# Four PSUM banks for the scores and two for the transposed scores, in place of three and three

## The chip, the cores and the metric

The kernel runs on one core of one Trainium2 chip. The core has five engines, each with its own instruction queue that runs in a fixed order: TensorE (PE in the rows; PEld is its weight load), VectorE (DVE), ScalarE (ACT), GpSimd (POOL) and SyncE (SP), which only starts transfers here. They wait for each other through semaphores. Matmul results land in PSUM, which has eight banks of 512 float32 values for each of 128 partitions. The metric is the device time of one execution, in microseconds (us); less is better.

## The reference, cut to what matters

Eight sequences of 512 tokens with 128 features pass a pre-norm transformer layer: attention with 16 heads of 8 features, then a mixture of eight experts with the two best chosen for each token.

```python
# x: (8, 512, 128), H = 16 heads, hd = 8
def attn(x):
    Q, K, V = (split_heads(x @ W.T + b) for W, b in ((Wq, bq), (Wk, bk), (Wv, bv)))
    scores = einsum('bhqd,bhkd->bhqk', Q, K) / sqrt(hd)
    out = einsum('bhqk,bhkd->bhqd', softmax(scores), V)
    return merge_heads(out) @ Wo.T + bo

def ffn(t):                     # E = 8 experts, F = 512
    logits = t @ Wr.T + br
    top_v, top_i = top_k(logits, 2)
    router_w = scatter(top_i, softmax(top_v))
    h = relu(einsum('bsd,efd->bsef', t, W1) + b1)
    o = einsum('bsef,edf->bsed', h, W2) + b2
    return layer_norm(t + einsum('bsed,bse->bsd', o, router_w)) * gamma + beta

x = x + attn(layernorm(x))
x = x + ffn(layernorm(x))
```

## The kernel before, in words

The kernel has two stages. The first does the attention of all eight batches and sends each token's row to the regions of its two experts in DRAM; the second runs the experts over these rows, 256 rows at a time, and sums the results. The change touches the first stage alone.

The first stage is one long row of beats, numbered T from -18 to 150, written out by hand for every engine. A beat treats one tile of 128 queries of one sequence against one group of four heads; a group of four heads takes four beats (one for each tile of 128 tokens) and a batch sixteen. For each of the four heads g of a beat, TensorE makes two products:

- the scores S (L807): 128 queries by 512 keys, into a bank of `s_psum`. VectorE reduces them to the negated maximum of each query (L641). A bank is free again when its reduction is done (semaphore `max_done`).
- the transposed scores ST (L822), six beats later, when the maxima of a whole group have been turned and written into extra rows of the operands, so that the products come out already shifted: 128 keys by 512 queries, into a bank of `st_psum`. ScalarE takes their exponential into `pt` (L545). A bank is free again when its exponential is done (`exp_done`).

Eight beats after the scores the value products (L892, `values`) multiply `pt` with the values, for the four heads side by side, and accumulate over the four tiles of keys.

So the two kinds of banks are rings. With S_BANKS and ST_BANKS the waits on TensorE are:

```python
pe.wait_ge(max_done, k - S_BANKS + 1)      # L806, ahead of score product k
pe.wait_ge(exp_done, k - ST_BANKS + 1)     # L821, ahead of transposed score product k
```

TensorE's order in a beat is S0, ST0, S1, ST1, then the beat's side tasks, then S2, ST2, S3, ST3, then the values. The side tasks share one PSUM bank (`side_psum`); each waits until the one before it has been taken out. By the place of the beat in its batch (T mod 16) they are: the turn of the maxima SHIFT at 0, 4, 8, 12 (L844, one short transpose), the turn of the attention output TURN at 1, 5, 9, 13 (L848), the turn of the normalised input XT at 2 (L852), the projections K at 3 and Q at 6 (L854), the values V at 7 and the output projection O at 11 (L828), the output's turn OT at 10, X2T at 14 (L865), the router's LOGITS at 15 (L871), and, after the values of the beat at 3, the counts of tokens by expert (L875). In the first batch the tasks of a batch before it are missing, in the last those for a batch after it.

ScalarE's order in a beat is (every fourth beat) the copy of the value sums (L537), then the exponentials of the four heads, with the copies of side tasks between or behind them; at T mod 16 = 0 it also normalises the next batch (L563, four instructions) behind its exponentials, at 13 and 14 the second normalisation (L574, L580, L581). VectorE's order is the four reductions, then its share of the side tasks and of the routing. GpSimd does the small steps of normalisation and placement and starts eight indirect transfers for each batch (L489) that send the rows.

In the beats 2 to 5, before the first transposed scores, the expert weights are turned on TensorE (L925), four sets to a beat, through the same ring of banks as the transposed scores (`weights_bank`, L290). ScalarE copies each set out (L588), and for the first eight sets VectorE then subtracts that copy from the bank to keep the rest that the copy's rounding lost (L712). TensorE turns set n when set n - ST_BANKS is through both (L921, L922).

After beat 127 no scores are left, and in the beats 128 to 133 TensorE makes transposed scores and values alone.

Of the kernel before, what the change touches and what calls it, by code (L numbers as in the profile page):

```python
# [54 lines left out]
FIRST_BEAT = -18  # L55
LAST_BEAT = GROUPS * (B - 1) + 38
PLACE_STEPS = 1 + TILES + 5
S_BANKS = 3
ST_BANKS = 3
PT_SLOTS = 4  # L60
KQ_LOADS = 2 * 4 + 1
PARTS = ((0, 0, 1), (0, 1, 0))
# [105 lines left out]
def attention(nc, x, Wq, bq, Wk, bk, Wv, bv, Wo, bo, Wr, br, W1, b1, W2, beta, kept, sent, parts):  # L168
    xres, ident, fill = kept.xres, kept.ident, kept.fill
    with ExitStack() as ctx:  # L170
# [6 lines left out]
        def psum(name, banks=1):  # L177
            return ctx.enter_context(nc.psum_tensor(name, [P, banks, 512], F32))
# [70 lines left out]

        s_psum = psum("s_psum", S_BANKS)  # L250
        st_psum = psum("st_psum", ST_BANKS)
        pv_psum = psum("pv_psum")
# [35 lines left out]
        def weights_bank(n):  # L288

            return st_psum[:, n % ST_BANKS]  # L290

# [207 lines left out]
        def _(act):  # L499
# [31 lines left out]
            def beat(T):  # L531
# [7 lines left out]
                for g in range(4):  # L539
                    if n is not None:  # L540
                        k = 4 * n + g
                        act.wait_ge(st_made, k + 1)
                        if n >= PT_SLOTS and g == 0:
                            act.wait_ge(pv_made, n - PT_SLOTS + 1)
                        nc.scalar.activation(pt[:, n % PT_SLOTS, g, :], st_psum[:, k % ST_BANKS, :], ACT.Exp,  # L545
                                             scale=SCALE).then_inc(exp_done, 1)
# [54 lines left out]
        def _(dve):  # L601
# [32 lines left out]
            def maxima(T, g):  # L634
                n = scores_of(T)
                if n is None:
# [3 lines left out]
                at = 4 * g + n % 4  # L640
                nc.vector.tensor_reduce(mneg[:, (n // 4) % 2, at:at + 1], s_psum[:, k % S_BANKS, :], AX_X, ALU.max,  # L641
                                        negate=True).then_inc(max_done, 1)
# [136 lines left out]
        def _(pe):  # L779
# [18 lines left out]
            def scores(T, g):  # L798
# [4 lines left out]
                if n % 4 == 0 and g == 0:  # L803
                    pe.wait_ge(kq_in[c], 16 * KQ_LOADS * (b + 1))
                if k >= S_BANKS:
                    pe.wait_ge(max_done, k - S_BANKS + 1)  # L806
                mm(s_psum[:, k % S_BANKS, :], qs[:, c, P * (n % 4):P * (n % 4) + P], ks[:, c, g, :],  # L807
                   start=True, stop=True).then_inc(s_made, 1)

            def scores_t(T, g):  # L810
# [6 lines left out]
                if k == 0:  # L817
                    pe.wait_ge(w_high, 2 * E)
                    pe.wait_ge(w_low, E)
                if k >= ST_BANKS:  # L820
                    pe.wait_ge(exp_done, k - ST_BANKS + 1)  # L821
                mm(st_psum[:, k % ST_BANKS, :], ks[:, c, g, P * (n % 4):P * (n % 4) + P], qs[:, c, :],  # L822
                   start=True, stop=True).then_inc(st_made, 1)
# [442 lines left out]
```

## Time and profile before

| | |
|---|---|
| timed runs | 805.07, 807.39, 807.94 us; median 807.39 us |
| profiled execution | 803.33 us, span 800.6 us from its first to its last instruction |
| TensorE busy | 632.7 us (79% of the span) |
| VectorE busy | 497.3 us (62%) |
| ScalarE busy | 452.0 us (56%) |
| GpSimd busy | 257.0 us (32%) |
| score products (L807) | 512, from 28.8 to 537.0 us |
| transposed score products (L822) | 512, from 67.7 to 553.3 us |

The busy shares are means over stages with different limits: the beats fill the time from some 28 to 560 us, the experts come from some 600 us on. A matmul's row begins when the product enters the array and its end is modelled; a product of 512 columns follows the one before it after 0.23 us where nothing holds it up and the clock is full, although its own row is 0.39 us long, so that rows of successive products overlap. Where a product had to wait, its own row begins with its weight load.

### The profile page before, as it was taken

Reading aid. Unit: us, or ns where it says so; the run is one execution under the profiler, and the core shown is the slowest. Engines: PE = TensorE matmul, PEld = TensorE weight load, DVE = VectorE, ACT = ScalarE, POOL = GpSimd, SP = SyncE. Lnnn points to the kernel's source line nnn. Section 1 sums busy time; section 2 is a strip of 40 time slices with the busy share of each in tenths; the row PEclk is TensorE's granted clock in tenths of the full one; section 3 lists DMA queues with packets and bytes.
Section 4 is the critical chain, followed back from the end, with each engine's and each line's share of the span. In section 5 each row is a group of like instructions: output and inputs, shape, how many; then the busy total and the mean of one; then the engine's idle time right before and its main releaser. Section 6 shows DMA issues by size and latency. Waiting matters only on the chain. (4 is left out here: it accounts for less than half of the span.)

```text
span 800.6 us, 13372 instructions
## 1 busy us (share of the span) xinstructions
PE 632.7 (79%) x3718; PEld 398.9 (50%) x3718; DVE 497.3 (62%) x1319; ACT 452.0 (56%) x945; POOL 257.0 (32%) x462
## 2 busy tenths in 40 slices
PE   4068999998998998999899899898209998999300
PEld 2045555554554554555454455453109888888200
DVE  3088887885885886787588578671203444444483
ACT  4036777875875785686586576686104444444142
POOL 6010010223123115024022211313434555555486
PEclk9999999999998999899899899999658999999755
DMA  1492122023122114012202310100032222222352
GB/s 43 141 303 86 42 61 81 23 61 94 36 61 88 35 28 127 22 42 82 66 23 66 96 29 23 47 1 15 16 100 70 62 65 62 67 61 62 107 161 69
DMA packets 54214, 54.45 MB, mean 68 GB/s; under 512 B 8286, under 2 KB 37514, under 8 KB 54164
## 3 DMA queue, kind: packets, MB, share of 16 engines
q1 hardware_dynamic: 48372, 44.19, 19.6%
q0 software_dynamic: 4416, 8.53, 3.0%
q10 hardware_dynamic: 1376, 1.13, 0.4%
q8 instruction: 23, 0.38, 0.2%
q14 instruction: 27, 0.22, 0.1%
HBM read 29.01 MB, written 24.81 MB: 67 GB/s over the span
## 5 line engine op out<-in xcount | busy, mean ns | idle before, releaser
L641 DVE TENSOR_REDUCE mneg<-s_psum 128x1 f32<-128x512 f32 x512 | 326.7, 685 | 105.7 <-PE s_psum L807 80.2
L545 ACT ACTIVATE pt<-st_psum 128x512 f32<-128x512 f32 x512 | 282.1, 596 | 109.0 <-PE st_psum L822 100.8
L807 PE MATMUL s_psum<-ks,qs 128*128 128x512 f32 x512 | 236.6, 467 | 34.5 <-DVE mneg L641 25.7
L822 PE MATMUL st_psum<-qs,ks 128*128 128x512 f32 x512 | 205.2, 405 | 1.5 <-ACT pt L545 0.9
L807 PEld LDWEIGHTS s_psum<-ks,qs 128*128 128x128 f32 x512 | 98.9, 194 | 162.8 <-DVE mneg L641 111.3
L892 PE MATMUL pv_psum<-pt,vst 128*16 128x512 f32 x1024 | 138.5, 615 | 0.0
L822 PEld LDWEIGHTS st_psum<-qs,ks 128*128 128x128 f32 x512 | 98.6, 193 | 22.5 <-ACT pt L545 8.9
L1116 ACT ACTIVATE hid<-h_psum,b1c 128x256 f32<-128x256 f32 x144 | 57.1, 472 | 67.4 <-PE h_psum L1232 63.5
L1066 POOL DMA_INDIRECT results<-res,goal_now x72 | 71.6, 994 | 37.8 <-issue 37.8
L1239 PE MATMUL y_psum<-w2t,hid 128*128 128x128 f32 x576 | 71.8, 279 | 0.0
L1239 PEld LDWEIGHTS y_psum<-w2t,hid 128*128 128x128 f32 x576 | 68.1, 194 | 0.4 <-ACT hid L1116 0.2
L489 POOL DMA_INDIRECT sent<-xrow,placeu x64 | 62.3, 973 | 18.4 <-issue 18.4
L460 POOL TENSOR_TENSOR vareps<-moments,eps 128x4 f32<-128x4 f32 x8 | 1.6, 200 | 162.6 <-DVE moments L724 162.6
L1165 DVE COPY goal_now<-goals 128x1 uint32 x72 | 11.1, 154 | 62.8 <-DMA results<-res,goal_now 54.4
L1230 PE MATMUL h_psum<-xh,w1h 128*128 128x256 f32 x144 | 44.1, 306 | 1.3 <-DVE xl L1141 1.2
L1218 PE MATMUL x_psum<-ident,lot 128*128 128x128 f32 x74 | 16.6, 308 | 34.2 <-DMA lot<-sent 34.0
L1232 PE MATMUL h_psum<-xh,w1l 128*128 128x256 f32 x144 | 41.1, 285 | 0.0
L1231 PE MATMUL h_psum<-xl,w1h 128*128 128x256 f32 x144 | 41.0, 285 | 0.0
L892 PEld LDWEIGHTS pv_psum<-pt,vst 128*16 128x16 f32 x1024 | 17.0, 95 | 43.2 <-issue 27.2
L378 POOL TENSOR_TENSOR vareps<-moments,eps 128x4 f32<-128x4 f32 x8 | 1.6, 201 | 102.0 <-DVE moments L611 102.0
L1108 ACT CAST xh<-x_psum 128x256 fp32r<-128x256 f32 x37 | 13.8, 372 | 35.0 <-PE x_psum L1218 34.6
L537 ACT COPY pvs<-pv_psum 128x512 f32<-128x512 f32 x32 | 18.8, 588 | 24.1 <-remote 12.0
(161 smaller groups left out, 694.2 us busy)
## 6 DMA issues: line engine op xcount, KB each, us to landing
parts<-high SPq DMA_DIRECT2D x32, 256.0 KB, 3.0
ks<-parts SPq DMA_DIRECT2D x128, 48.0 KB
qs<-parts SPq DMA_DIRECT2D x128, 48.0 KB
lot<-sent SPq DMA_DIRECT2D x37, 132.0 KB
parts<-low SPq DMA_DIRECT2D x16, 256.0 KB, 3.1
got<-results SPq DMA_DIRECT2D x16, 256.0 KB, 3.4
xres<-in_L_attn_x_dram SPq DMA_DIRECT2D x8, 256.0 KB, 6.6
pt<-in_L_ffn_W_dram SPq DMA_DIRECT2D x1, 2048.0 KB, 15.3
```

Of the source, the lines that this page charges most:

```text
L489: nc.gpsimd.indirect_dma_start(out=sent, out_offset=bass.IndirectOffsetOnAxis(ap=placeu[:, j, k:k + 1], axis=0), in_=xrow[:, k, j, :], in_ ...
L545: nc.scalar.activation(pt[:, n % PT_SLOTS, g, :], st_psum[:, k % ST_BANKS, :], ACT.Exp, scale=SCALE).then_inc(exp_done, 1)
L641: nc.vector.tensor_reduce(mneg[:, (n // 4) % 2, at:at + 1], s_psum[:, k % S_BANKS, :], AX_X, ALU.max, negate=True).then_inc(max_done, 1)
L807: mm(s_psum[:, k % S_BANKS, :], qs[:, c, P * (n % 4):P * (n % 4) + P], ks[:, c, g, :], start=True, stop=True).then_inc(s_made, 1)
L822: mm(st_psum[:, k % ST_BANKS, :], ks[:, c, g, P * (n % 4):P * (n % 4) + P], qs[:, c, :], start=True, stop=True).then_inc(st_made, 1)
L892: ins = mm(pv_psum[32 * g:32 * g + 16, 0, :], vst[:, b % 2, n % 4, 4 * (q % QUADS) + g, :], pt[:, n % PT_SLOTS, g, :], start=(n % 4 == 0), ...
L1066: nc.gpsimd.indirect_dma_start(out=results, out_offset=bass.IndirectOffsetOnAxis(ap=goal_now[:, h:h + 1], axis=0), in_=res[:, h, :], in_of ...
L1116: nc.scalar.activation(hid[:, f, :], h_psum[:, f, 0:SLOTS], ACT.Relu, bias=b1c[:, FC * e + f:FC * e + f + 1]).then_inc(relu_act, 1)
L1230: mm(dst, w1h[:, k, :], xh[:], start=True, stop=False)
L1231: mm(dst, w1h[:, k, :], xl[:], start=False, stop=False)
L1232: mm(dst, w1l[:, k, :], xh[:], start=False, stop=True).then_inc(h_made, 1)
L1239: ins = mm(y_psum[:, h, 0:D], hid[:, f, P * h:P * h + P], w2t[:, FC * e + f, :], start=(f == 0), stop=(f == FC - 1))
```

## The change

Two numbers change places for one bank. The score ring has four banks, so that score product k waits for the reduction of product k - 4 and not of k - 3; the ring of the transposed scores has two, so that transposed product k waits for the exponential of k - 2 and not of k - 3. The expert weights go through two banks as well: set n waits for set n - 2. PSUM stays full with eight banks (4 + 2 + 1 + 1). On every engine the instructions and their order stay the same.

```diff
 FIRST_BEAT = -18
 LAST_BEAT = GROUPS * (B - 1) + 38
 PLACE_STEPS = 1 + TILES + 5
-S_BANKS = 3
-ST_BANKS = 3
+S_BANKS = 4
+ST_BANKS = 2
 PT_SLOTS = 4
```

## Rows read from the trace of the kernel before

**Rows 1.** Waits of TensorE, whole span: total us, times, longest us.

```profile
PE s_psum L807 <- DVE mneg L641: 25.7, 9, 13.7
...
PE st_psum L822 <- ACT pt L545: 0.9, 4, 0.2
```

**Rows 2.** Waits of TensorE between 186 and 538 us.

```profile
PE s_psum L807 <- DVE mneg L641: 10.0, 5, 3.7
...
PE side_psum L875 <- DVE low L648: 2.4, 4, 0.6
```

**Rows 3.** Busy us by stretch (instructions) of PE, PEld, DVE, ACT, POOL; granted clock; DMA.

```profile
250.00:264.00 14.00, 10.90 (x45) 5.18 (x42) 5.92 (x11) 5.58 (x12) 2.46 (x3) 0.76 0.26 83
264.00:314.00 50.00, 48.94 (x274) 27.31 (x272) 42.36 (x103) 37.94 (x77) 13.44 (x28) 1.00 0.18 50
506.00:517.00 11.00, 8.15 (x47) 3.85 (x40) 5.47 (x11) 5.60 (x12) 3.52 (x4) 1.00 0.09 29
```

**Rows 4.** Timeline of beats 80 and 81: start us, us, instruction.

```profile
350.57 1.63 ACT L545 ACTIVATE pt<-st_psum 128x512 f32<-128x512 f32 x3
...
351.18 0.40 PE L822 MATMUL st_psum<-qs,ks 128*128 128x512 f32 x1
...
351.64 0.39 PE L822 MATMUL st_psum<-qs,ks 128*128 128x512 f32 x1
...
351.96 1.05 PE L892 MATMUL pv_psum<-pt,vst 128*16 128x512 f32 x8
...
352.74 1.63 ACT L563 ACTIVATE xn<-xres,shift,rstd 128x128 f32<-128x128 f32 x4
...
354.28 2.00 ACT L545 ACTIVATE pt<-st_psum 128x512 f32<-128x512 f32 x4
...
354.65 0.39 PE L822 MATMUL st_psum<-qs,ks 128*128 128x512 f32 x1
...
355.11 0.39 PE L822 MATMUL st_psum<-qs,ks 128*128 128x512 f32 x1
```

**Rows 5.** Timeline of beat 130, without scores; in brackets the engine's idle us before.

```profile
544.34 1.09 ACT L545 ACTIVATE pt<-st_psum 128x512 f32<-128x512 f32 x2 [0.53 <-PE st_psum L822]
...
544.99 0.19 PEld L822 LDWEIGHTS st_psum<-qs,ks 128*128 128x128 f32 x1 [0.66 <-ACT pt L545]
544.99 0.49 PE L822 MATMUL st_psum<-qs,ks 128*128 128x512 f32 x1 [0.22 <-ACT pt L545]
...
545.41 1.05 PE L892 MATMUL pv_psum<-pt,vst 128*16 128x512 f32 x8
```

**Rows 6.** Timeline of beat 9, a beat without side task.

```profile
77.73 2.06 ACT L545 ACTIVATE pt<-st_psum 128x512 f32<-128x512 f32 x4 [0.90 <-PE st_psum L822]
...
78.23 0.40 PE L822 MATMUL st_psum<-qs,ks 128*128 128x512 f32 x1
...
78.70 0.40 PE L822 MATMUL st_psum<-qs,ks 128*128 128x512 f32 x1
```

**Rows 7.** Timeline of beats 56 and 57.

```profile
254.74 0.63 PE L822 MATMUL st_psum<-qs,ks 128*128 128x512 f32 x1
...
255.51 1.58 ACT L545 ACTIVATE pt<-st_psum 128x512 f32<-128x512 f32 x3
...
256.40 0.63 PE L822 MATMUL st_psum<-qs,ks 128*128 128x512 f32 x1
...
259.39 0.63 PE L822 MATMUL st_psum<-qs,ks 128*128 128x512 f32 x1
...
259.82 0.63 PE L807 MATMUL s_psum<-ks,qs 128*128 128x512 f32 x1
```

**Rows 8.** Timeline after the last beat with transposed scores, VectorE and GpSimd.

```profile
562.67 0.38 DVE L724 BATCH_NORM_AGGREGATE moments<-stats 128x2 f32<-128x6 f32 x4
...
564.26 0.21 POOL L460 TENSOR_TENSOR vareps<-moments,eps 128x4 f32<-128x4 f32 x1
```

**Rows 9.** Timeline of beat 2, VectorE's subtractions of the weights.

```profile
52.03 1.89 DVE L712 TENSOR_TENSOR w1l<-st_psum,w1h 128x512 fp32r<-128x512 f32 x3 [1.14 <-ACT w1h L588]
```

## The prediction

> **What bounds the kernel now.** I read the waits of TensorE first, because the change touches nothing but two waits of that engine. Over the whole span it waited 25.7 us for the row maxima that free a score bank and 0.9 us for the exponentials that free a transposed-score bank [rows 1]. By that view the bank goes from the side that never runs short to the side that does. The second reading takes it back. Of the 25.7 us, 13.7 us are one wait near the start, when VectorE is held up by a load; 10.0 us lie between 186 and 538 us in five waits [rows 2], the longest 3.7 us. They fall into what I call late stretches: one in each of six batches, from the third on, around the beat at T mod 16 = 8, where for some us nothing comes out of TensorE and both VectorE and ScalarE stand still. That leaves about 2 us.
>
> Then the busy time of each engine by stretch: between two late stretches TensorE is busy 48.94 of 50 us at a granted clock of 1.00 (2.4 GHz), VectorE 42.36 and ScalarE 37.94 [rows 3]. TensorE is the bound there and its instructions run in a fixed order, so each pause before a transposed score lengthens the kernel by itself, unless TensorE waits a little later for something that did not move.
>
> Last, the order of time inside single beats. I write S0 to S3 for a beat's four score products, ST0 to ST3 for its transposed ones, e0 to e3 for the exponentials of these. TensorE's order is S0 ST0 S1 ST1, a side task, S2 ST2 S3 ST3, values. With three banks ST3 waits for e0 and ST2 for e3 of the beat before, long done. With two, ST2 waits for e0 and ST3 for e1. The question is how soon after e0 ST2 starts today.
>
> **What a wait costs.** The weight load in front of ST carries the wait. At 544.99 a load that waited for e0 begins 0.05 us after e0's end (544.34 + 0.60 = 544.94); its matmul is followed by the next group after 0.42 us, where 0.32 us stand between ST3 and the values in a beat without the wait [rows 4, 5]. So a wait that ends late puts the product's stream 0.05 + 0.10 = 0.15 us behind the end of the exponential: 0.05 for the release, 0.10 for the load that no longer runs under the product before it. Any ST that starts today less than 0.15 us after the exponential it will need is delayed by the difference.
>
> The Trainium skill, TensorE: Matmul & The Clock Gate, section "Architectural detail: the array is 16× 32×32, not 1× 128×128", says that TensorE's queue can pull weight loads ahead of matmuls in flight; by that rule the load could be done before the wait ends, and the delay would be 0.05 us after the exponential. The row at 544.99 speaks against it here, since that load itself sat idle 0.66 us for the exponential. The sum by the rule would be some 4 us smaller.
>
> **The change part by part.**
>
> *Beats whose side task is the short shift transpose* (every fourth beat). ST2 at 351.18, e0 ends at 350.57 + 0.60 = 351.17: new start 351.32, 0.14 later. ST3 at 351.64; e1 starts 0.49 after e0 (two take 1.09) [rows 5] and ends at 351.66: new start 351.81, 0.17 later [rows 4]. S3 and ST3 move with ST2, so the larger counts. There are 17 such beats from beat 12 on, without those of the late stretches and without the one in each batch that follows on the counts, where TensorE comes late anyway: 17 × 0.16 = 2.7 us.
>
> *The beat after the normalisation of the next batch* (ScalarE's four instructions of L563, 352.74 to 354.37, hold back e0). e0 runs 354.28 to 354.88, ST2 stood at 354.65: 0.37 later; ST3 stood at 355.11, e1 ends at 355.33 (four take 2.00, so 0.48 apart): also 0.37 [rows 4]. Six batches have it: 2.2 us.
>
> *Bare beats*, with no side task that delays ST2: five in the first batch, three in the last, where no next batch is projected. ST2 at 78.23, e0 ends at 77.73 + 0.60 = 78.33: 0.25. ST3 at 78.70, e1 ends at 78.82: 0.27 [rows 6]. 8 × 0.27 = 2.2 us.
>
> In the other beats (turns, projections, values, logits) the side task leaves ST2 more than 0.3 us behind e0's end, so nothing.
>
> *Late stretches.* ScalarE catches up with a copy and then e0 to e2 back to back, while TensorE runs at 1.2 GHz for a while (granted 0.76 over 14 us) [rows 3]. ST2 stood at 254.74; e0 ends at 255.51 + 0.60 = 256.11, so it starts at 256.26. S3 no longer waits for the maximum, but it stands behind ST2: 0.43 later (the spacing at this clock, 259.39 to 259.82), ST3 at 257.12 where it stood at 256.40 [rows 7]. That is 0.7 us, and with the load at half clock about 0.8: six times, 4.8 us. The bound below is 2.4, if half of the pause falls on work that would have run at the lower clock.
>
> *The end*, six beats with transposed scores alone. There ST3 waits for e0 already (544.99). With two banks ST2 takes that place and ST3 waits for e1, 544.34 + 1.09 = 545.43: 0.48 us a beat [rows 5], 2.9 us. From there GpSimd's chain is later than TensorE's: its sends end at 564.26, while the moments that it takes up next are ready at 563.05, 1.2 us before [rows 8]. The sends hang on counts taken in the fourth of these beats and on a cast that VectorE comes to in the sixth, before its transposed scores are through, so the sixth's delay is hidden: 2.4 us.
>
> *The first beats, where the expert weights are turned through the same banks.* With two banks the third and fourth set of a beat wait one subtraction later each time; a subtraction takes 0.60 us (three in 1.89) [rows 9], and this happens in two beats: 1.2 us. Against it, the fourth score bank removes the 2 us (25.7 less 13.7 less 10.0) of waits for a maximum in these beats, part of which only moves the wait elsewhere. I count zero, between -0.8 and +1.2.
>
> Sum: 2.7 + 2.2 + 2.2 + 4.8 + 2.4 + 0 = 14.3 us. The profiled execution took 803.33 us, so 817.6; it lies 4.1 us under the median of the timed runs (807.39), and on the median the sum gives 821.7. Bounds of the terms: the first three 3.5 (only the release counts) to 7.5, late stretches 2.4 to 5, end 1.9 to 2.9, first beats -0.8 to 1.2, together 7 to 16.6, or 814.4 to 824.
>
> The fourth score bank gains nothing elsewhere: the waits between 186 and 538 us name the maxima five times and all in late stretches [rows 2], where S3 stands behind an ST2 that now waits as long.
>
> **Rivals.**
>
> *The delay is swallowed.* Each batch has two places where TensorE waits for others: the counts (2.4 us in four waits) [rows 2] and the late stretch. If those are timed by work that doesn't move with TensorE (GpSimd's sends, SyncE's loads), delays inside a batch are lost in them, and the bare beats and the end remain: 2.2 + 2.4 = 4.6 us, 812. For it: nothing in the profile names what starts a late stretch. Against: it comes at the same beat of each batch, and the counts hang on products of the same batch, which move along. Chance 0.13.
>
> *The score side was the real limit* (the other side). If the five waits of 10.0 us for a maximum fall away with the fourth bank, because S3 and what stands behind it run on through a late stretch, 10.0 + 2.0 are gained against 7.1 + 2.4 lost: 2.5 us faster, 804.9. It decides as soon as more than the 9.5 us come back. Against it: ST2 stands ahead of that S3 and waits for the same late ScalarE. Chance 0.05.
>
> *The short pauses also cost clock.* If the added pauses bring a stretch at 1.2 GHz into each of seven batches, each costs what the one at 250 to 264 shows, 14 × 0.24 = 3.4 us: 24 us more, 845. Against it: at 506 to 517 TensorE stood idle for nearly 3 us and the granted clock stayed at 1.00 [rows 3]. The Trainium skill, TensorE: Matmul & The Clock Gate, section "A second HAM failure mode: psum-queue depth-cycling", describes such a case: cycling through PSUM banks with small idle times between groups made the clock swing. Chance 0.06.
>
> **How the numbers follow.** The forecast has 0.76, and 821.5 us as its time. The three timed runs lie 0.4% apart; 0.5%, 4 us, is about what a measurement can tell from no change. The forecast and the clock rival are slower; the swallowed case, at +4.6, falls half in slower and half in the same; the score rival is half the same, half faster. Slower 0.88, same 0.09, faster 0.03. Forecast alone: 814 to 825. The range of 811 to 826 takes in most of the swallowed case.
>
> **What would show it.** In the changed profile the waits of TensorE must name ScalarE's exponentials before the transposed scores, some 14 us or less in all, in short pieces; shift beats about 0.16 us longer, the beat at 353 about 0.37 longer, turn and projection beats unchanged; the beats with transposed scores alone must take 0.48 longer; the late beat 0.8 longer; the stretch between late stretches still at clock 1.00. If shift beats keep their length, a weight load does not wait as I read it. If the beats lengthen and the total does not, the delay is swallowed.

## The result, and the profile after

| | before | after |
|---|---|---|
| median of the timed runs | 807.39 us (804.04 to 810.54, 10 runs) | 818.74 us (815.91 to 820.38, 8 runs) |
| profiled execution | 803.33 us, span 800.6 us | 815.72 us, span 812.9 us |

The changed kernel is slower: 1.0145 times the time of before, with a 95% interval of 1.0124 to 1.0167. The forecast was 821.5 us, and the sum behind it 14.3 us; the medians lie 11.35 us apart, the two profiled executions 12.4.

The page of after: the span, and three groups of TensorE with busy us, mean ns, idle us before them and what ended most of it; below them the third group on the page of before.

```profile
span 812.9 us, 13373 instructions
...
PE 640.1 (79%) x3718; PEld 397.6 (49%) x3718; DVE 498.7 (61%) x1319; ACT 456.8 (56%) x945; POOL 257.0 (32%) x462
...
L822 PE MATMUL st_psum<-qs,ks 128*128 128x512 f32 x512 | 211.0, 414 | 22.2 <-ACT pt L545 18.2
...
L807 PE MATMUL s_psum<-ks,qs 128*128 128x512 f32 x512 | 232.8, 461 | 21.9 <-DVE mneg L641 13.1
...
L822 PEld LDWEIGHTS st_psum<-qs,ks 128*128 128x128 f32 x512 | 98.0, 192 | 61.2 <-ACT pt L545 46.3
```

```profile
L822 PEld LDWEIGHTS st_psum<-qs,ks 128*128 128x128 f32 x512 | 98.6, 193 | 22.5 <-ACT pt L545 8.9
```

The wait has changed sides. TensorE's waits for a maximum fall from 25.7 to 13.1 us, the one long wait near the start, and its waits for an exponential rise from 0.9 to 18.2 us [rows 1]. The short new pauses do not stand there but with the weight loads, where the wait sits: 46.3 us behind exponentials, where it was 8.9.

The waits between 186 and 552 us after the change (total us, times, longest us):

```profile
PEld st_psum L822 <- ACT pt L545: 31.2, 54, 4.7
...
PE st_psum L822 <- ACT pt L545: 16.5, 6, 4.4
```

The five waits for a maximum [rows 2] are gone, and five for an exponential, 16.1 us, stand in their place, one in each of the first five late stretches; the sixth of the second row is 0.4 us long and belongs to the beats without scores. In the last late stretch TensorE waits 3.1 us as well, but the profile names no engine for it. No time came back there.

Busy us by stretch after the change, around the late stretch of beat 56, behind it, and at the last one (columns as in [rows 3]):

```profile
254.00:268.00 14.00, 9.94 (x50) 4.67 (x43) 6.16 (x11) 5.98 (x12) 2.63 (x3) 0.88 0.29 88
268.00:318.00 50.00, 48.90 (x270) 26.89 (x269) 42.24 (x104) 37.91 (x77) 13.02 (x28) 1.00 0.17 47
514.00:525.00 11.00, 7.88 (x37) 3.70 (x29) 4.24 (x7) 4.57 (x10) 3.03 (x4) 0.84 0.08 25
```

Between late stretches the granted clock stays at 1.00 with the new pauses. In this late stretch it was 0.88 where it had been 0.76; in the last one 0.84 where it had been 1.00 [rows 3], with half clock in the late beat itself (0.50 from 520 to 522 us).

Beats 80 and 81 after the change, the shift beat and the one behind the normalisation:

```profile
356.24 1.78 ACT L545 ACTIVATE pt<-st_psum 128x512 f32<-128x512 f32 x3
...
356.89 0.19 PEld L822 LDWEIGHTS st_psum<-qs,ks 128*128 128x128 f32 x1 [0.19 <-ACT pt L545]
356.89 0.50 PE L822 MATMUL st_psum<-qs,ks 128*128 128x512 f32 x1
...
357.23 0.40 PE L807 MATMUL s_psum<-ks,qs 128*128 128x512 f32 x1
...
360.09 2.25 ACT L545 ACTIVATE pt<-st_psum 128x512 f32<-128x512 f32 x4
...
360.71 0.19 PEld L822 LDWEIGHTS st_psum<-qs,ks 128*128 128x128 f32 x1 [0.36 <-ACT pt L545]
```

e0 starts at 356.24 and ends 0.60 us later, and the load of ST2 begins at 356.89, 0.05 us behind that end; the next product follows 0.34 us later, where an unhindered one follows after 0.23. These are the 0.05 and the 0.10 of the working, and before the load of ST2 stood in nobody's way [rows 4].

Beat 9, a bare one: ST2's load waits for e0 here too, and ST2 is followed by S3 after 0.34 us [rows 6].

```profile
77.95 2.27 ACT L545 ACTIVATE pt<-st_psum 128x512 f32<-128x512 f32 x4 [0.91 <-PE st_psum L822]
...
78.60 0.19 PEld L822 LDWEIGHTS st_psum<-qs,ks 128*128 128x128 f32 x1 [0.43 <-ACT pt L545]
```

Beats 56 and 57, a late stretch after the change:

```profile
260.21 0.29 PEld L822 LDWEIGHTS st_psum<-qs,ks 128*128 128x128 f32 x1 [3.20 <-ACT pt L545]
260.21 0.80 PE L822 MATMUL st_psum<-qs,ks 128*128 128x512 f32 x1 [2.89 <-ACT pt L545]
260.80 0.63 PE L807 MATMUL s_psum<-ks,qs 128*128 128x512 f32 x1
...
263.45 0.50 PE L807 MATMUL s_psum<-ks,qs 128*128 128x512 f32 x1
263.79 0.40 PE L822 MATMUL st_psum<-qs,ks 128*128 128x512 f32 x1
```

ST2 waits for e0 and runs at half clock (0.59 us to the next product). But from 263.45 on, in the next beat, products follow each other after 0.34 and 0.24 us, at full clock, where before that beat still ran at half clock, with 0.43 between products [rows 7].

The beats without scores, and the steps behind them:

```profile
555.01 1.09 ACT L545 ACTIVATE pt<-st_psum 128x512 f32<-128x512 f32 x2 [0.81 <-PE st_psum L822]
555.66 0.19 PEld L822 LDWEIGHTS st_psum<-qs,ks 128*128 128x128 f32 x1 [0.89 <-ACT pt L545]
...
575.30 0.38 DVE L724 BATCH_NORM_AGGREGATE moments<-stats 128x2 f32<-128x6 f32 x4
...
576.39 0.22 POOL L460 TENSOR_TENSOR vareps<-moments,eps 128x4 f32<-128x4 f32 x1
```

ST2 waits for e0 and ST3 for e1, and the beat takes 3.08 us where it took 2.60. The moments are ready 0.7 us before GpSimd takes them, where it was 1.2 [rows 8].

### The profile page after: what moved, and what is told of

Read it like the earlier page. It is cut to its first block and busy times, and to the rows that moved or that the text cites. A ratio compares the mean times of both kernels' runs of the same rounds, so it can differ in the third digit from the quotient of the medians.

```text
span 812.9 us, 13373 instructions
## 1 busy us (share of the span) xinstructions
PE 640.1 (79%) x3718; PEld 397.6 (49%) x3718; DVE 498.7 (61%) x1319; ACT 456.8 (56%) x945; POOL 257.0 (32%) x462
## 5 line engine op out<-in xcount | busy, mean ns | idle before, releaser
L545 ACT ACTIVATE pt<-st_psum 128x512 f32<-128x512 f32 x512 | 285.1, 596 | 114.1 <-PE st_psum L822 103.7
L807 PE MATMUL s_psum<-ks,qs 128*128 128x512 f32 x512 | 232.8, 461 | 21.9 <-DVE mneg L641 13.1
L822 PE MATMUL st_psum<-qs,ks 128*128 128x512 f32 x512 | 211.0, 414 | 22.2 <-ACT pt L545 18.2
L822 PEld LDWEIGHTS st_psum<-qs,ks 128*128 128x128 f32 x512 | 98.0, 192 | 61.2 <-ACT pt L545 46.3
L537 ACT COPY pvs<-pv_psum 128x512 f32<-128x512 f32 x32 | 18.8, 589 | 30.9 <-remote 18.2
```

## The experiments

The working names a chain that can be cut at several places. Theory A is that chain: two banks for the transposed scores make ST2 wait for e0, and the cost is what the single beats show.

### Each ring by itself

e1 leaves the scores their three banks and takes one from the transposed scores alone; e2 goes the other way.

```diff
 # e1
 S_BANKS = 3
-ST_BANKS = 3
+ST_BANKS = 2
 # e2
-S_BANKS = 3
-ST_BANKS = 3
+S_BANKS = 2
+ST_BANKS = 4
```

> Three score banks and two for the transposed scores: the loss of one bank alone, without the bank given to the scores (one bank of PSUM stays unused). Theory A (the whole loss is ST2 and ST3 of a beat waiting for e0 and e1, and the fourth score bank pays only in the first beats, where the expert weights are turned through the same ring): the beats from 68 us on have the same lengths as in the changed kernel to 0.02 us outside the late stretches, the first transposed score comes 0.8 to 1.5 us later than in the changed kernel, and the time is 0 to 2 us above the changed kernel's 818.7. Rival B (the fourth score bank gives something back all along, and the net +11 us is a larger loss less this gain): shift and bare beats come longer than in the changed kernel, and the time is 825 to 835.

Measured: 820.4 us (818.14 to 821.72, 4 runs), ratio to before 1.0156 [1.0111, 1.0201]. Beat 80 of e1:

```profile
359.21 1.78 ACT L545 ACTIVATE pt<-st_psum 128x512 f32<-128x512 f32 x3
...
359.86 0.19 PEld L822 LDWEIGHTS st_psum<-qs,ks 128*128 128x128 f32 x1 [0.19 <-ACT pt L545]
```

It is beat 80 of after, 2.97 us later, and from the first transposed score on every beat but those of the late stretches has the length it has in after, within 0.03 us. The whole loss is the third bank of the transposed scores; the fourth score bank gives nothing there. It does give something in the first beats, where the waits of TensorE between 49 and 72 us in e1 have a row that after lacks:

```profile
PE s_psum L807 <- DVE mneg L641: 1.5, 2, 1.2
```

The first transposed score came 2.9 us later than in after, where 0.8 to 1.5 were expected: beats 4 and 5, which hold these waits, account for 1.9, and the rest stands in the beats before, partly where this execution had a granted clock of 0.77 (50 to 56 us) and after 1.00. In size this part of the expectation missed.

> The opposite split, two score banks and four for the transposed scores. Theory A, applied to the score side with the rows of the kernel before (a product can stream 0.15 us after the end of the reduction that frees its bank; S2 then waits for the reduction of S0, S3 for that of S1): shift beats 0.45 to 0.64 us longer, the beats at T mod 16 = 1 and 2 0.1 to 0.25, bare beats 0.4 to 0.7, others at most 0.12; 18 to 20 us in all without the late stretches, the six beats without scores about 0.2 us shorter each: 824 to 829. Rival B (the score side has room, as VectorE is held up only near the start): within 4 us of the kernel before.

Measured: 824.6 us (823.99 to 825.41, 3 runs), ratio 1.0211 [1.017, 1.0252], within the range of theory A. Weight loads of e2's beat 80:

```profile
364.85 0.19 PEld L807 LDWEIGHTS s_psum<-ks,qs 128*128 128x128 f32 x1 [0.46 <-DVE mneg L641]
...
365.45 0.19 PEld L807 LDWEIGHTS s_psum<-ks,qs 128*128 128x128 f32 x1 [0.30 <-DVE mneg L641]
```

With two score banks S2 and S3 wait for the first and second reduction, and since a reduction takes longer than an exponential, the shift beat grows by 0.46 us (after: 0.18). The four banks of the transposed scores give 0.5 us a beat in most beats without scores, where 0.2 were expected, and the beats outside the late stretches lose 16 us in all, where 18 to 20 were expected; that the total fits all the same is in part luck, as the first beats of this execution came 3.4 us later than before. So each ring, with two banks, waits for its own reader.

### Does the late stretch swallow delays?

What starts the late stretch was open. Before the change, around beat 72:

```profile
315.31 0.39 PE L822 MATMUL st_psum<-qs,ks 128*128 128x512 f32 x1
...
315.55 0.96 POOL L489 DMA_INDIRECT sent<-xrow,placeu  x1 [0.30 <-issue]
...
316.82 0.96 POOL L489 DMA_INDIRECT sent<-xrow,placeu  x1 [0.31 <-issue]
...
319.75 2.48 DVE L641 TENSOR_REDUCE mneg<-s_psum 128x1 f32<-128x512 f32 x4 [3.79 <-remote]
320.19 1.58 ACT L545 ACTIVATE pt<-st_psum 128x512 f32<-128x512 f32 x3
```

The products at 315 us are taken up by VectorE and ScalarE only at 319.75 and 320.19; "remote" names no engine of the core. The seventh and the eighth of GpSimd's sends start in between. e3 (three and three banks) and e4 (four and two) hold the eight sends of a batch back by one wait, until the maxima of the beat at T mod 16 = 7 are taken, so that they start some two beats later:

```diff
+if b < B - 2:
+    pool.wait_ge(max_done, 4 * (GROUPS * b + 40))
 nc.gpsimd.tensor_tensor(fence[:], zero[:], zero[:], ALU.add)
```

> The kernel before (three and three banks) with one wait more on GpSimd: the eight indirect sends of a batch start when VectorE has reduced the scores of beat T mod 16 = 7, about two beats later than before, so that they no longer run beside SyncE's stores and loads of the beat at 6. Theory C (a late stretch comes from sends and loads running at once): the beats at T mod 16 = 8 fall from 8.5 to about 3.5 us and those at 9 from 4.4 to 3.5, six times: 25 to 35 us faster, 772 to 782. Rival D (the late stretch comes from the sends alone, or from something that belongs to the beat at 8): it moves along to the beats at 10 and 11, or stays; within 5 us of the kernel before.

> The changed kernel (four and two banks) with the same later sends. Theory A with C: with the late stretches gone the change costs what the sum gives without them: the warm beats 7.1 us, six more shift beats 0.9 us, the end 2.4 us: 10 to 11 us more than three and three banks with later sends. If the late stretches stay (D), the difference of the two is 9 to 14 us as without the later sends.

Measured: e3 806.32 us (803.93 to 808.06, 10 runs), ratio 0.9984 [0.9957, 1.0011]; e4 817.85 us (817.7 to 820.64, 4 runs), ratio 1.0137 [1.0092, 1.0181]. A stretch of before, and below it two of e3:

```profile
314.00:322.00 8.00, 4.63 (x22) 2.04 (x25) 2.94 (x5) 3.65 (x9) 2.88 (x3) 0.80 0.54 159
```

```profile
314.00:322.00 8.00, 8.00 (x47) 4.72 (x46) 5.54 (x9) 5.80 (x12) 4.36 (x6) 1.00 0.59 175
322.00:330.00 8.00, 4.28 (x21) 1.71 (x20) 3.08 (x7) 2.50 (x6) 3.64 (x4) 1.00 0.36 94
```

Before, TensorE was busy 4.63 of 8 us from 314 to 322; here it is busy throughout, with the transfers still there (a DMA share of 0.59), and the gap stands two beats later. In all six batches the beat at T mod 16 = 8 lost its extra 3.3 to 5.4 us and the one at 10 has 4.0 to 5.8 more. So the late stretch goes with the sends, as D has it. Theory C expected it gone; but e3 left other transfers beside the sends, so by itself it does not clear them. The last late stretch does, where the sends ran alone (at the end of the next section). e4 is 11.5 us over e3: the change costs the same when the stretch stands elsewhere, and it is not the stretch that hides delays.

### Shorter exponentials

e5 (three and three) and e6 (four and two) take the exponential of 256 of the 512 columns; the other half of `pt` is left out.

```diff
-nc.scalar.activation(pt[:, n % PT_SLOTS, g, :], st_psum[:, k % ST_BANKS, :], ACT.Exp,
+nc.scalar.activation(pt[:, n % PT_SLOTS, g, 0:S // 2], st_psum[:, k % ST_BANKS, 0:S // 2], ACT.Exp,
```

> The kernel before (three and three banks) with exponentials of 256 of the 512 columns; the other half of each tile of weights is left out and the value products read what lies there. It is the reference for the next run. Every theory: TensorE remains the bound of the warm beats, which keep their lengths; the six beats without scores get about 0.2 us shorter each; 0 to 5 us below the kernel before.

> The changed kernel (four and two banks) with the same half exponentials. Theory A (the loss is ST2 and ST3 waiting for e0 and e1, 0.15 us behind their end): an exponential that ends about 0.27 us sooner frees the bank in time, so shift beats and bare beats lose nothing, the beat at T mod 16 = 1 0.1 us or nothing, the beats without scores about 0.25 each; with -1 to +3 for the late stretches 1 to 5 us above three and three banks with half exponentials, in place of 11. Rival G (the loss is in the two-bank ring itself, such as a release that takes longer or weight loads that can no longer run ahead, whatever the exponential lasts): shift beats 0.1 to 0.2 us longer as before, 8 to 12 us above.

Measured: e5 800.24 us (796.74 to 803.38, 4 runs), ratio to before 0.9926 [0.9887, 0.9966]; e6 807.86 us (806.25 to 809.72, 8 runs), 1.0027 [1.0004, 1.005]; e6 less e5 is 7.6 us. e5 lies 5.9 us under the runs of before that were timed beside it (806.12 us), where 0 to 5 were expected: thirteen beats with scores became 0.2 us shorter, which were to keep their lengths. Beat 80 of e6:

```profile
352.42 0.84 ACT L545 ACTIVATE pt<-st_psum 128x256 f32<-128x256 f32 x2
...
352.86 0.19 PEld L822 LDWEIGHTS st_psum<-qs,ks 128*128 128x128 f32 x1
```

e0 is over 0.38 us after its start, and ST2's load waits for nothing. The shift beats grow by at most 0.04 us and not by up to 0.18, the beats behind the normalisation by 0.01 and not 0.35, the bare ones by at most 0.06: beat by beat the wait is that of theory A. The total lies between the ranges of A (1 to 5 us) and of its rival G (8 to 12) and decides nothing. By the two traces it is 4.1 us in the late stretches and the beats behind them, 1.2 at the end, and 2.4 in the first beats, where eight turned weights took 1.94 us in e6 and the same eight 1.06 in after. For the late stretches at most 3 were expected and for the first beats nothing; I had not allowed for the scatter of either.

### What the sends do

e7 was meant to space the sends in four pairs, each after one more beat (three and three banks).

```diff
 for j in range(TILES):
+    if b < B - 2 and j % 2 == 0:
+        pool.wait_ge(max_done, 4 * (GROUPS * b + 37 + 2 * k + j // 2))
     nc.gpsimd.indirect_dma_start(...)
```

> The kernel before with the eight sends of a batch in four pairs, which start when VectorE has reduced the scores of the beats at T mod 16 = 5, 6, 7 and 8. Theory H (the standstill of TensorE's results comes when five or more sends follow each other without a pause): no late stretch, beats at 8 and 9 as short as in the second batch; 25 to 35 us faster than the kernel before, 772 to 783. Rival D (the sends cost a standstill of 4 to 5 us in each batch however they are spaced): it moves by a beat or two, the time stays within 5 us of the kernel before.

Measured: 805.68 us (802.38 to 810.6, 10 runs), ratio 0.9995 [0.9967, 1.0022], the late stretches where they were. At first I read this as the end of theory H. GpSimd's rows in e7 say otherwise (the added lines shift its line numbers by two):

```profile
308.37 1.06 POOL L491 DMA_INDIRECT sent<-xrow,placeu  x1 [0.17 <-issue]
309.74 0.96 POOL L491 DMA_INDIRECT sent<-xrow,placeu  x1 [0.30 <-issue]
311.00 0.96 POOL L491 DMA_INDIRECT sent<-xrow,placeu  x1 [0.30 <-DVE mneg L643]
```

The sends still start 1.26 us apart: each wait was over when GpSimd came to it. The run says nothing on spacing. e8 and e9 wait for later beats, so that the waits bind: e8 one send for each of the beats at T mod 16 = 5 to 12, e9 four at once and four behind beat 10.

```diff
 # e8, ahead of each send
+if b < B - 2:
+    pool.wait_ge(max_done, 4 * (GROUPS * b + 38 + TILES * k + j))
 # e9, ahead of the fifth
+if b < B - 2 and k == 1 and j == 0:
+    pool.wait_ge(max_done, 4 * (GROUPS * b + 43))
```

> The run before (pairs of sends) changed nothing because its waits were always over when GpSimd came to them: in its trace the eight sends of a batch stand 1.26 us apart, as in the kernel before. Here each of the eight sends of a batch waits for the maxima of one more beat, T mod 16 = 5 to 12, so that they start about 3.5 us apart (3/3 banks). Theory H, the late stretch comes of sends that stand close together: it is gone, the beats at T mod 16 = 8 and 9 are 5.4 and 0.9 us shorter in five to six batches and nothing is longer elsewhere, some 30 us less in all, 770 to 782 us. Theory I, the stretch comes once in a batch after so many sends whatever their spacing: it moves to the beats at T mod 16 = 10 to 13 and the total stays, 803 to 812 us. Theory J, each send costs its own part of the stretch: the loss is spread over the beats 6 to 13, some 0.7 us each, and the total stays as well, without a half-clock stretch in between perhaps 795 to 805 us.

> The first four sends of a batch start as in the kernel before, 1.26 us apart, the other four wait for the maxima of the beat at T mod 16 = 10 (3/3 banks). Theory H in the form that it takes more than four close sends to make the late stretch: gone, 770 to 782 us. Theory H in the form that two or three close sends suffice: two shorter stretches, or the one at the same place. Theory I, counted sends: the stretch comes after the fifth or sixth send, at T mod 16 = 11 or 12, total 803 to 812 us.

Measured: e8 771.01 us (770.26 to 772.27, 4 runs), ratio to before 0.9561 [0.9523, 0.9599]; e9 773.55 us (773.25 to 774.21, 4 runs), 0.9598 [0.956, 0.9637]. GpSimd in e8, and two stretches to be held against [rows 3]:

```profile
300.66 0.96 POOL L491 DMA_INDIRECT sent<-xrow,placeu  x1 [2.09 <-DVE mneg L643]
304.13 0.96 POOL L491 DMA_INDIRECT sent<-xrow,placeu  x1 [2.52 <-DVE mneg L643]
```

```profile
250.00:264.00 14.00, 14.00 (x82) 7.92 (x81) 12.36 (x28) 9.84 (x19) 3.56 (x5) 1.00 0.17 49
264.00:314.00 50.00, 48.84 (x274) 26.91 (x276) 41.41 (x97) 38.34 (x78) 14.07 (x29) 1.00 0.24 70
```

Theory H holds: the same eight sends, 3.5 us apart, and the late stretch is gone from all six batches. The beats at T mod 16 = 8 are 29.7 us shorter in all and those at 9, which ran at half clock, 4.7 us; no other beat changed by more than 0.12 us, save for 1.6 us in the first beats, which the change of the sends does not reach. TensorE is busy 14.00 of 14 us where it was 10.90. In e9 the same beats are as short, and in three of the six batches the beat at T mod 16 = 12, behind the second four sends, is 0.7 to 1.1 us longer, which is what it lies over e8. e8 is faster than before and after alike, 4.4% under before.

e10 makes the change on e8. e11 (three and three banks) has six sends close together and two behind beat 10:

```diff
 # e10, on e8
-S_BANKS = 3
-ST_BANKS = 3
+S_BANKS = 4
+ST_BANKS = 2
 # e11, on e9
-if b < B - 2 and k == 1 and j == 0:
+if b < B - 2 and k == 1 and j == 2:
```

> One send a beat as in the run of that name, with the change (4/2 banks). There are no late stretches here, so the change costs what the beats show by themselves: 17 shift beats and its kin, the beats behind a normalisation and the bare ones as measured (6.6 us), the six beats at T mod 16 = 8, now ordinary shift beats, 0.18 us each (1.1), the end 2.4, the first beats 0 with a scatter of 2: 10.1 us over the 3/3 kernel with one send a beat, 779 to 784 us. The rival, that the cost of the change hangs on the late stretches beyond the beats: under 7 us more, 774 to 778. If the denser stream with its pauses lowered the clock: over 785.

> Six sends of a batch close together, 1.26 us apart, the last two wait for the maxima of the beat at T mod 16 = 10 (3/3 banks). If the first five or six sends already make the late stretch, it is there at the beat at T mod 16 = 8 at about its full length, some 800 us; if it takes the seventh or eighth, it is gone as with four and four, 770 to 778 us; if its length goes with the number of close sends above four, it is there at about half, 780 to 792 us.

Measured: e10 782.39 us (778.99 to 783.09, 5 runs), ratio to before 0.971 [0.9687, 0.9733], 11.4 us over e8. Its beats behave as in after (0.18, 0.35 and 0.3 us), the six at T mod 16 = 8 are 0.18 longer like any shift beat, the end costs 2.5; from the beat of the first transposed scores to GpSimd's step behind the last it loses 10.7 us against e8, where 10.1 were expected. The stretch of e10 through all its inner batches, 1.00 where after had 0.96 over the batches:

```profile
186.00:528.00 342.00, 334.40 (x1841) 179.95 (x1843) 270.07 (x633) 256.00 (x510) 89.47 (x170) 1.00 0.19 56
```

e11, a single run: 778.65 us. It lies just under the 780 to 792 us expected of a late stretch of half the length. Its beats at T mod 16 = 8 are 1.2 to 1.8 us longer than e9's, 9.0 us over six batches, and ScalarE's waits on "remote", of which e8 has none between 186 and 552 us, are back:

```profile
ACT vst L526 <- remote: 8.9, 4, 2.4
```

Four close sends cost nothing at that beat, six cost 1.5 us a batch, eight 4.9 and the half clock behind it: the length goes with how many sends are close, and grows faster than their number.

## Why the prediction was right or wrong

**The shift beats** (predicted 2.7 us): 0.18 us where T mod 16 is 0, 0.11 to 0.18 where it is 12; 2.6 us in all. Right. e6 shows the cause: with a shorter exponential the pause is gone.

**The beat behind the normalisation** (2.2): 0.35 each, 2.1 us. Right.

**Bare beats** (2.2): 0.12 to 0.30, 1.9 us. Right in place; those at T = 15, 114 and 115 were over-priced, since I took one beat for all eight.

**Turns, projections, values, logits** (nothing): 0.00 to 0.03 us. Right.

**The end** (2.4): six beats 0.49 us longer, and GpSimd 12.1 us later than before where the last scores were 9.7 later: 2.4 us, the sixth beat's part hidden as argued. Right.

**The first beats** (zero, from -0.8 to 1.2): the beat with the first transposed scores begins at 66.68 where it began at 66.58. The gain of the fourth score bank is real: e1, without it, lost 1.9 us in beats 4 and 5. But between executions this place scatters by more than the term: the seven kernels with three and three banks, which are the same up to there, begin that beat between 66.28 and 68.07 us, the four with four and two between 66.65 and 68.79. Their clock differs; before and, below it, e8, between 61 and 64.5 us, granted 1.00 and 0.52:

```profile
61.00:64.50 3.50, 2.98 (x20) 2.38 (x20) 2.69 (x6) 2.05 (x4) 0.00 (x0) 1.00 0.45 162
```

```profile
61.00:64.50 3.50, 3.38 (x15) 3.20 (x16) 1.86 (x4) 1.17 (x2) 0.00 (x0) 0.52 0.39 146
```

That the term came out near zero in the two profiled executions is therefore luck.

**The late stretches** (4.8, at least 2.4) are the step that failed, a term of the right sign and the wrong size. The late beat itself grew by 0.5 to 1.8 us, 5.5 over six, more than the 4.8: by 0.76 on average in the first five, near the 0.8, and by 1.76 in the last, where the clock fell as it had not before. But the next beat, in which TensorE still ran at half clock before in five batches, got 2.7 us shorter over the six (0.4 longer in one of them), because in most full clock was back sooner [rows 7]; the 4.8 priced the pause and left out that beat, and only the bound of 2.4 allowed for work at the lower clock. Net 2.9 us. It is no constant either: the same difference is 3.5 us between e1 and before, 1.1 between e4 and e3 (the beats at T mod 16 = 8 to 11), 4.1 between e6 and e5. In e10, without late stretches, the six beats cost 1.1 us.

Sum of what the profile showed: 2.6 + 2.1 + 1.9 + 2.4 + 0.1 + 2.9 = 12.0 us; the expert stage starts 12.1 later. The sum of the prediction, 14.3, is 2.3 over it, of which 1.9 are the late stretches.

**The rivals.** That the delay is swallowed fell: e4 moved the stretch, e10 has none, and both cost 11.4 to 11.5 us. That the score side was the limit fell: the waits for a maximum of [rows 2] went, and as many for exponentials, 16.1 us against 10.0, stood in their place. That the pauses cost clock fell in the stretches between: 1.00 from 268 to 318 us, and in e10 from 186 to 528. The one half-clock spell that the change added came with a pause of over 3 us, in the last late stretch. The Trainium skill, TensorE: Matmul & The Clock Gate, section "A second HAM failure mode: psum-queue depth-cycling", tells of a clock that oscillates when a kernel cycles through PSUM banks with short idle times; these rows, with added pauses of 0.1 to 0.4 us, do not show it.

**What I said would show it.** The view of TensorE's waits was to name the exponentials in short pieces, 14 us or less. It names them, 18.2 us, but the five longest waits, 16.1 us, are late stretches, and the short pieces stand with the weight loads (46.3 us, mostly idle time that cost nothing, as the loss is 12). The Trainium skill, TensorE: Matmul & The Clock Gate, section "Architectural detail: the array is 16× 32×32, not 1× 128×128", says that TensorE's queue can pull a weight load ahead of products in flight. In this trace a load that waits for an exponential was not loaded ahead: at 356.89 it starts with its product, 0.05 us after the exponential, as the row of before had suggested.

**What I did not ask.** The late stretches were 34 us, more than anything the banks could give or take. I treated their cause as given ("nothing in the profile names what starts a late stretch"). The sends stood in the same stretch of the trace.

What stays open is how close sends delay the moment at which VectorE and ScalarE take up products that TensorE had started some 4 us before. That they do is shown (e3, e8, e9, e11). The Trainium skill, Perfetto Trace Analysis, section "DMA Instruction — SWDGE (GPSIMD)", says that the recorded end of such a send is the end of making its descriptors and not of moving its data. The trace agrees: the eighth send around beat 120 of before is recorded until 510.44 us, and its packets move from 511.0 to 511.4. ScalarE in that late stretch, and below it the transfers between 505 and 511.5 us, their busy share in 40 slices, the packets, and the packets of the sends' queue (q0):

```profile
510.60 0.58 ACT L537 COPY pvs<-pv_psum 128x512 f32<-128x512 f32 x1 [3.02 <-remote]
```

```profile
DMA  0000038000000560000008300000091000000900
...
DMA packets 162, 0.34 MB, mean 52 GB/s; under 512 B 82, under 2 KB 82, under 8 KB 162
...
q0 software_dynamic: 162, 0.34, 15.4%
```

All packets are the sends', 160 of them those of the last five. Each send's move within 0.4 us, 1.26 us apart, and are through before those of the next begin; still VectorE stands still for 4.6 us and ScalarE for 3.0. So neither other transfers nor a pile of unfinished sends is needed for a late stretch; in the five before it SyncE's transfers ran as well.

## What to carry to other kernels

A ring of PSUM banks is judged by the distance in the stream: take the release of the bank as it would be with one bank fewer, add 0.05 us for the release and 0.10 for the weight load that is no longer hidden, and compare with where the product starts today; a total of waits by engine does not tell which ring is short. Where results of one engine come late for two others at once, look for what else starts at that place in every repetition, move it, and then space it. And before a run that should have changed the spacing of something is taken as an answer, read the spacing in its trace.

## What the runs showed of the hardware

- With eight indirect sends started by GpSimd 1.26 us apart, VectorE and ScalarE both take up products of TensorE late, by 2 to 5.5 us, and in five of six batches TensorE then runs at half clock for a while: 34 us over six batches (before against e8). Four such sends cost nothing at that beat (e9; the second four cost 0.7 to 1.1 us in three of six batches) and six 1.5 us (e11); eight that start 3.5 us apart cost nothing (e8). The data of the sends need not pile up for it: around beat 120 of before the packets of each of the last five sends were through in 0.4 us, before those of the next began.
- A pause of several us is no certain loss of clock: at the last late stretch the granted clock was 1.00 before the change and 0.84 after it, and behind the pause that ended at 260.21 us full clock was back a beat sooner than before.
- In e6, between 52 and 56 us, turned weights took twice their time (1.94 us for eight) while the granted clock of the window reads 1.00. The trace has no record of the clock there: its first, full clock, begins at 58.07 us in e6 and at 48.91 in e5, and the eight behind 58.51 took 1.04 us. So a 1.00 ahead of the first record is no reading; the durations are.
